# First layer of a graph network: three count products in one block, with the counts as the stationary side

**Trace summary.** How to read it: one execution, slowest core, us unless ns; L and a number is a source line. 1 busy time by engine, 2 the same in 40 slices (tenths; PEclk the granted TensorE clock), 3 DMA queues, 4 the chain that set the end, 5 groups by cost and what they waited for, 6 DMA issues and landing times. The chain is left out here.

```text
span 6641.5 us, 83518 instructions
## 1 busy us (share of the span) xinstructions
PE 4064.6 (61%) x15966; PEld 2538.3 (38%) x16229; DVE 3326.1 (50%) x7035; ACT 785.3 (12%) x2444; POOL 3458.1 (52%) x3349
## 2 busy tenths in 40 slices
PE   6868850004588557878874666888888854444431
PEld 5744430002233234444443553544444433333331
DVE  6876640007998445666656773221221245555556
ACT  1210000001100002222221001001010002222210
POOL 0058877774400007777772103755746727777761
PEclk6569985555598778888897998989989865555555
DMA  4311110001166447777774555766767643333331
GB/s 119 95 54 41 41 41 2 2 2 70 66 255 259 153 138 209 214 213 213 211 211 140 147 148 201 247 222 243 247 227 243 222 130 82 82 83 81 82 88 50
DMA packets 517443, 925.61 MB, mean 139 GB/s; under 512 B 100819, under 2 KB 349896, under 8 KB 476692
## 3 DMA queue, kind: packets, MB, share of 16 engines
q1 hardware_dynamic: 411438, 757.65, 34.8%
q0 software_dynamic: 105824, 165.90, 11.0%
HBM read 696.59 MB, written 226.65 MB: 139 GB/s over the span
## 5 line engine op out<-in xcount | busy, mean ns | idle before, releaser
L2655 POOL DMA_INDIRECT l_gathered<-l_table,l_st x816 | 775.7, 951 | 855.1 <-issue 778.9
L421 POOL DMA_INDIRECT by_src<-src_rec,src_pos x784 | 874.7, 1116 | 573.6 <-ACT attr_turned L723 334.9
L1742 POOL DMA_INDIRECT l_edges_by_src<-l_by_src,l_edges_st x816 | 787.0, 965 | 703.7 <-ACT l_edges_st L1782 455.4
L1742 POOL DMA_INDIRECT l_edges_by_src<-l_q,l_edges_st x816 | 773.2, 948 | 364.3 <-issue 242.6
L2724 PE MATMUL psum<-l_blocks,l_rows 128*128 128x512 f32 (+1 forms) x2016 | 816.8, 565 | 2.3 <-ACT l_rows L2666 2.3
L1821 PE MATMUL psum<-l_rows,l_edges_hot_t 128*128 x1632 | 443.0, 452 | 560.4 <-DVE l_scores L2794 540.0
L1640 PE MATMUL psum<-pair_hot_weight,pair_hot_dst 128*128 128x512 f32 x1200 | 637.0, 672 | 182.0 <-DVE pair_hot_dst L1630 176.1
L2683 DVE TENSOR_SCALAR l_hot<-iota,l_loc,l_weight 128x128 f32<-128x128 f32 x816 | 223.8, 357 | 918.0 <-PE psum L2740 914.2
L1821 PEld LDWEIGHTS psum<-l_rows,l_edges_hot_t 128*128 128x128 f32 x1632 | 379.1, 330 | 628.7 <-issue 628.7
L2724 PEld LDWEIGHTS psum<-l_blocks,l_rows 128*128 128x128 f32 x2016 | 373.0, 198 | 419.6 <-issue 414.7
L2189 PE MATMUL psum<-l_sum_counts,l_sum_rows 128*128 128x512 f32 (+1 forms) x1050 | 410.7, 554 | 132.7 <-DMA l_sum_counts<-counts 72.3
(11 more groups left out here) (481 smaller groups left out, 5672.2 us busy)
## 6 DMA issues: line engine op xcount, KB each, us to landing
l_blocks<-pair_blocks SPq DMA_DIRECT2D x216, 1024.0 KB
l_sum_counts<-counts SPq DMA_DIRECT2D x75, 1600.0 KB, 8.1
pair_blocks<-pair_block SPq DMA_DIRECT2D x75, 1024.0 KB
l_edges_loc<-loc_by_tile SPq DMA_DIRECT2D x416, 128.0 KB, 3.1
l_rows<-l_edges_by_src SPq DMA_DIRECT2D x204, 256.0 KB, 3.6
l_sum_rows<-l_rows SPq DMA_DIRECT2D x204, 256.0 KB, 2.6
attr_then_counts<-in_edge_attr SPq DMA_DIRECT2D x14, 1568.0 KB
counts<-attr_then_counts SPq DMA_DIRECT2D x13, 1600.0 KB
```

Source lines behind the costliest of these rows:

```text
L421: pool.indirect_dma_start(table, bass.IndirectOffsetOnAxis(ap=pos[:, e:e + 1], axis=0), rec[:, e, :], None).then_inc(s_out[g % R], 16)
L1742: pool.indirect_dma_start(a[:, r, g, :], None, table_src, bass.IndirectOffsetOnAxis(ap=st[:, r, g:g + 1], axis=0))\
L2655: pool.indirect_dma_start(sent[:, p, g, :], None, by_type, bass.IndirectOffsetOnAxis(ap=st[:, p, g:g + 1], axis=0))\
```

**Starting point.**

- median of 3 runs: 6652.84 us (6646.75 to 6661.9)
- the profiled execution, its own time: 6643.58 us
- its span in the profile: 6641.5 us
- TensorE busy in the span: 4064.6 us (61%)
- VectorE busy in the span: 3326.1 us (50%)
- mean granted TensorE clock: 0.75 of full speed
- HBM traffic over the span: 139 GB/s

**Reference program.**

```python
def _L0_gnn_ref(feat, src, dst):
    THETA = (0.5, 0.3, 0.2, 0.1)
    deg = segment_sum(ones, dst, num_segments=3125)
    d_invsqrt = power(clip(deg, 1.0, None), -0.5)[:, None]
    h = THETA[0] * feat
    for k in range(1, len(THETA)):
        scaled = feat * d_invsqrt
        agg = segment_sum(scaled[src], dst, num_segments=3125)
        feat = feat - agg * d_invsqrt
        h = h + THETA[k] * feat
    return h
...
h = maximum(layernorm(x), 0.0)
x = x + _L0_gnn_ref(h, src, dst)
```

**Change tried.** The three products, the updates between them and all the work beside them become one block. The function of the product goes, and so do the blocks of the updates.

- A window of 128 x 128 counts is the stationary side, and the 128 x 128 scaled rows move. The sums come out as nodes by features, with nothing to transpose.
- The order of the sources is up, down and up again. The counts have five buffers, and the five slabs that the last product left are used again. The first loads are issued in the block of the norm.
- VectorE updates a window straight from PSUM, ScalarE scales it for the next product, and TensorE begins the next product bank by bank.
- ScalarE makes the hidden units of the distance terms, and the slot rows are turned in a single bank, in the midst of the third product. They take the distance terms' place in SBUF.

```diff
+        cnt = k.sb(ctx, "l0_counts", [P, U, NP])
+        scaled = k.sb(ctx, "l0_scaled", [P, 2, W, D])
...
+    U = 5
+    ascending, descending = list(range(W)), list(range(W - 1, -1, -1))
+    of_src = [ascending, descending, ascending]
+    bank_order = [banks[::-1], banks, banks]
...
+        layernorm(k, "ln0", k.x, h, ahead=first_loads)
...
+        def scale(act, r, w):
+            act.activation(scaled[:, r % 2, w, :], h[:, w, :], ACT.Copy, scale=k.dinv[:, w:w + 1]).then_inc(s_st, 1)
...
+        def update(v, r):
+            n = r * W
+            v.wait_ge(s_x, 1 + r * len(banks))
+            for p, bank in enumerate(bank_order[r]):
+                v.wait_ge(s_bank, r * len(banks) + p + 1)
+                for w in bank:
+                    v.scalar_tensor_tensor(h[:, w, :], k.psum[:, w * D:(w + 1) * D], minus[:, w:w + 1], h[:, w, :],
+                                           ALU.mult, ALU.add).then_inc(s_h, 1)
...
+        def vector(v):
+            cons["clear"](v)
...
+            terms["vector"](v)
+            update(v, 0)
+            visit["vector"](v)
+            update(v, 1)
+            slots["ends_of_chunks"](v)
+            cons["vector"](v)
+            slots["walls"](v)
+            rows_last["vector"](v)
+            update(v, 2)
...
+        def tensor(pe):
+            for r in range(ROUNDS):
+                for n, w in enumerate(of_src[r]):
+                    u = w % U
+                    pe.wait_ge(s_ld[u], 16 * uses[r, w])
...
+                    pe.wait_ge(s_st, r * W + staged + 1)
+                    mine = bank_order[r - 1] if n == 0 and r > 0 else bank_order[r]
+                    done = 0
+                    for p, bank in enumerate(mine):
+                        done += len(bank)
+                        if n == 0 and r > 0:
+                            pe.wait_ge(s_h, (r - 1) * W + done)
+                        for to in bank:
+                            ins = pe.matmul(k.psum[:, to * D:(to + 1) * D], cnt[:, u, to * P:(to + 1) * P],
+                                            scaled[:, r % 2, w, :], start=n == 0 and to == bank[0],
+                                            stop=n == W - 1 and to == bank[-1])
+                        if n == W - 1:
+                            ins.then_inc(s_bank, 1)
+                    if n < W - 1:
+                        ins.then_inc(s_used[u], 1)
+                    if r == ROUNDS - 1 and 4 <= n < 4 + 2 * slots["batches"] and n % 2 == 0:
+                        slots["turn"](pe, (n - 4) // 2)
+                    if r == ROUNDS - 1 and n == 4 + 2 * slots["batches"]:
+                        slots["turn_ends"](pe, rows_last["tensor"])
+        in_one_block(k, {"sync": sync, "gpsimd": visit["gpsimd"], "scalar": scalar, "vector": vector, "tensor": tensor})
```

**Outcome.** Run time went down by 2.1%.

The kernel after takes 6512.57 us (median of 8 runs, 6503.05 to 6515.82) against 6651.51 us before (8 runs, 6646.27 to 6661.9): a ratio of 0.9787, with a 95% interval of 0.9777 to 0.9798. The profiled execution took 6508.89 us.

The account below looks back on a forecast made before the run. TensorE was taken to bound only part of the first layer's 600 us; 19 + 423 + 8 + 8 + 4 = 462 us, a gain of about 138 us, 130 kept, gave 6523 us, range 6495 to 6570.

Parts of the forecast that it names:

- TensorE's products bound only part of the first layer's 600 us: First layer's norm to the second's: three products take 411 us together, the other 189 us are seams where TensorE waits.
- a product costs about 141 us with counts as the stationary side: First layer's products: 1250 matmuls of 128 columns at 0.113 us each, about 141 us a product, 12 us lost.
- the rival, weight loads that do not hide behind so short a matmul: Products: each pair costs about 0.22 us, a product 275 us, kernel near 6920 us; slower by over 0.2% given 0.03.
- two hand-overs cost about 4 us each: Between the first layer's products: two handovers by bank cost about 4 us each, 8 us in the sum.
- 4 us pass behind the last matmul: End of the first layer's stretch: the last update takes about 4 us.
- the first product begins 19 us after the layer's norm does: Start of the first layer's stretch: counts are fetched during the norm, so the first product starts some 19 us in.
- the slot rows' transposes take about 8 us inside the third product: First layer's third product: slot transposes inside it add about 8 us.
- VectorE stays behind TensorE: Beside the products: distance terms 122.5 us in one, visits about as long in the second, conservation scores 39.9 us in the third.
- shared queues might cost some 8 us: Loads of counts: they now share one queue with small loads, so 130 us of the 138 us gain is kept.

**Why the prediction was right, and where its terms were off.**

The kernel was forecast at 6523 us and took 6512.57. The main cause of the gain: the first layer's time outside its three products, the seams ahead of, between and behind them, fell. Before the change it was 600.0 - 410.8 = 189.2 us of the layer's 600.0, and after it 17.8 us ahead of the products and 11.1 us behind them. That is 160.3 us less: 17.9 us ahead of the first product, 39.7 and 93.9 us between products, 8.7 us behind the last. Of it 13.5 us went back into slower products (424.3 against 410.8 us of matmuls) and 6.8 us into the slot rows' matmuls, which came into the third product. What is left is 140.0 us, and the layer became 139.9 us shorter.

- **That TensorE's products bound only part of the first layer's 600 us, and the seams are what goes.** Right. For the seam ahead of the third product, the longest, two runs show the cause by a change of one line of order: when in the kernel before only ScalarE's sigmoid of the conservation scores was moved behind its copies of rows, the kernel took 6607.17 us, with the layer 39.7 us shorter; when in the kernel after the sigmoid was put ahead again, it took 6563.36 us, with 51.09 us of idle TensorE in front of the third product. ScalarE works through its instructions in order: before, the sigmoid waited 65.47 us for VectorE and the copies that the product needed ran 0.4 us behind it. The Trainium skill, "TensorE: Matmul & The Clock Gate", section "Architectural detail: the array is 16× 32×32, not 1× 128×128", says that ScalarE's and VectorE's queues are strictly first in, first out; the trace agrees, with those 65.47 us. The other seams are read from the timeline and were not taken apart by runs. Between the first and the second product, for instance, 32.9 of 39.7 us passed in VectorE's late start, copies, passes and block ends, and 6.8 us in waiting for counts that the block asked for only when it began.
- **That a product costs about 141 us with counts as the stationary side, 12 us lost in all.** Right: 424.3 us of matmuls for three products, 141.4 us each, 13.5 us lost. The form's price by itself: with the rows as the stationary side again, counts in stretches of 512 columns and the turning of the sums left out, the layer was 15.1 us shorter and the kernel took 6490.11 us. What the turning would have cost in its place was not measured. The price was taken from a row of short matmuls with changing weights in another layer, 0.113 us each, and it held: 309.48 / 2750 = 0.1125 us here. So the rival, weight loads that do not hide behind so short a matmul, at 0.22 us a pair, did not come. The Trainium skill, the same page, section "Back-to-back issue gap", gives a sustained spacing of about 81 ns for matmuls of 128 columns and 131 ns for 512 in a stream of weight loads and matmuls; as an estimate from these two figures, four short ones would cost 4 x 81 / 131 = 2.5 times one long one. The traces here, with float32, do not agree: a slab of 3200 columns takes 5.63 us in stretches of 128 columns and 5.42 us in stretches of 512, 1.04 times.
- **That two hand-overs cost about 4 us each.** This step missed: they cost TensorE nothing, as its matmuls run through both at full clock. It counted part of the update as a pause between two products, but VectorE begins on the first bank while TensorE still sums the others of the last source, and TensorE walks the banks of the next product in the same order. With the banks handed over all at once TensorE stood idle for 8.0 us twice, its matmuls lost 4.9 us more in all where the granted clock was lower behind the pauses (0.73 of full speed in a window of 10 us), and the kernel took 6535.03 us.
- **That 4 us pass behind the last matmul.** This term was mis-sized: 11.1 us. The last update is done 6.7 us after the matmuls, and the next norm then stands 4.44 us behind a block that clears semaphores, which now falls there. The two misses, 8 us too much and 7 us too little, almost cancel, so it is luck in part that the terms' sum, 462 us, lies so near the measured 460.1.
- **That the first product begins 19 us after the layer's norm does, since the counts are fetched during the norm.** Right: 17.8 us. With those loads issued in the products' own block the kernel took 6520.10 us, with the layer 6.3 us longer.
- **That the slot rows' transposes take about 8 us inside the third product.** Nearly: 6.8 us, with the last rows' matmuls beside them.
- **That VectorE stays behind TensorE,** so that it does not set the time. Right: its updates waited 72.0 us in all for TensorE, and TensorE never waited for them.
- **That shared queues might cost some 8 us,** the reserve between 138 and 130. Not needed: no count came late. This reserve is most of the 10.4 us between forecast and time.

The change also takes the sources, the slabs of counts, up, down and up again. That moved no time: with all three products upward, 75 slabs loaded instead of 65, the kernel took 6513.82 us. In the profiled executions the later layers, which the change does not touch, took 4237.2 us from that norm to the end of the span against 4230.4 before; that lies within the spread of the profiled executions here, 4230.4 to 4245.6 us, in which the kernel before with only the sigmoid moved took 4238.1 us.

**What to carry to other kernels.**

Look for an engine that works in order and has independent work ahead of what the critical engine waits for: here one activation moved behind the copies was worth 39.7 us by itself. Where one engine sums into several banks and another empties them, hand the banks over one at a time and let the next product walk them in the same order: here the update then hid behind the last source's matmuls and the next product's first ones, and the clock stayed up. Without it the layer took 25.6 us more. A dearer form of the matmul (0.2 us in 5.6 a slab, 5.1 us a product) that gives the sums in the form in which the next step reads them has to be weighed against the turning that it saves; here the copies of the turned sums ended 5.2 us behind a product before the change, and no run settles which is better.

**What the runs showed of the hardware that was not expected.**

- Matmul records of 128 columns of float32 (two to each matmul of the program), with a new weight load each, run at 0.1125 us, for 2750 in a row. The weight loads last 190 ns and more each in the trace, so they overlap each other and the matmuls: with 50 of them a slab costs 1.04 times what it costs with 14, mostly in stretches of 512 columns.
- VectorE read a bank of sums and TensorE summed into the others at the same time without a mark on either: 137 records of TensorE in each of the 15 us windows around the two hand-overs, at the pace of 92 in 10 us that it keeps elsewhere at full clock, and 6.55 us for VectorE's 25 updates at the second one, just as with TensorE idle in the run that handed all banks over at once.
- Behind a pause of 8.0 us the granted clock was 0.73 of full speed in a window of 10 us, between its two levels of 1.2 and 2.4 GHz. Two such pauses cost 4.9 us of slower matmuls.
- The granted clock also fell where TensorE did not pause. In the third product of the kernel after, TensorE, busy throughout by the profile, ran 42 records of one column for 5.8 us, from 2183.55 to 2189.33 us, and the clock went down to its lower level within them (window; its length; busy us and records of PE, PEld, DVE, ACT and POOL; the granted clock; DMA share; GB/s):

```profile
2184.00:2187.00 3.00, 3.00 (x29) 2.94 (x28) 0.00 (x0) 0.00 (x0) 0.00 (x0) 1.00 0.91 286
2187.00:2189.00 2.00, 2.00 (x12) 2.00 (x11) 0.00 (x0) 0.00 (x0) 0.00 (x0) 0.55 0.90 384
2189.00:2191.00 2.00, 2.00 (x11) 1.97 (x11) 1.53 (x22) 0.00 (x0) 0.00 (x0) 0.50 0.02 6
```

  The 600 records of the product behind them took 69.52 us, 1.5 us more than six times the 11.33 us of a row of 100 ahead of them. No run here moves those short matmuls elsewhere.
